# Gated recurrence with a feed-forward layer: the first FFN product with features on the partitions, and a routing test from the weights alone

### What is the reference?

```python
xn = layernorm(x)                          # x: 1 x 8192 x 512
z = sigmoid(xn @ W_z + b_z)                # fast and slow halves, 512 features together
ht = xn @ W_h + b_h
h = scan(h[t] = (1 - z[t]) * h[t-1] + z[t] * ht[t])
attn = sigmoid(h @ W_g + b_g) * h
shared = square(relu(xn @ Ws1)) @ Ws2      # 512 -> 256 -> 512
top_vals, top_idx = top_k(xn @ Wr, 2)      # 8 experts
prob = trunc(softmax(top_vals) as one-hot rows)   # nonzero only where a weight is exactly 1
routed = sum_e prob[:, e] * (square(relu(xn @ W1[e])) @ W2[e])
out = x + attn + shared + routed
```

### Which lines change?

The first FFN product is made like the others, with features on the partitions and 512 tokens as columns, in two blocks instead of four, and without the router's columns. Its result needs no transposes: ScalarE and VectorE make the high and low parts from SBUF. The logits, the two largest values and the gaps are no longer computed per token. In their place the last tile takes the distances between all pairs of router columns (and a share of their norms), sums them over the partitions with one matmul and compares the largest with a constant; the general path computes the logits itself where it runs. The products use six banks in turn, and the waits that free them and the order around the products follow. The router weights are loaded last, alone.

```diff
-    NPJ = 5
-    PU = 4 * K + SB
+    NPJ = 6
+    PU = 4 * K + KF
+    SAFE_DIST = 16.5 * 16.5 / D
+    NORM_SHARE = 1.0 / 64.0
...
-            def turned_hi_part(t, f):
-                act.wait_ge(turned, KF * t + f + 1)
-                act.activation(hidT_hi[:, f, :], tp[f][:, :], ACT.Copy).then_inc(turned_hi, 1)
+            def hid_hi_part(t, f):
+                act.wait_ge(hid_ready, KF * t + f + 1)
+                act.activation(hidT_hi[:, f, :], hid[:, f, :], ACT.Copy).then_inc(hid_hi_ready, 1)
...
-                for s in range(SB):
-                    act.wait_ge(products_done, PU * t + FFN1 + s + 1)
-                    reached(act, hid_ready, SB * t + s - 1)
-                    act.activation(relu[:, s % 2, :], pj_bank(FFN1 + s)[:, 0:F], ACT.Relu).then_inc(relu_ready, 1)
-                    if s == 1:
+                for f in range(KF):
+                    act.wait_ge(products_done, PU * t + FFN1 + f + 1)
+                    reached(act, hid_ready, KF * t - KF + f + 1)
+                    act.activation(relu[:, f, :], pj_bank(FFN1 + f)[:, :], ACT.Relu).then_inc(relu_ready, 1)
+                    if f == 0:
                         hi_part(t, K - 1)
+                for f in range(KF):
+                    hid_hi_part(t, f)
...
-            def turned_lo_part(t, f):
+            def hid_lo_part(t, f):
+                dve.wait_ge(hid_hi_ready, KF * t + f + 1)
+                dve.tensor_tensor(hidT_lo[:, f, :], hid[:, f, :], hidT_hi[:, f, :].bitcast(F32),
+                                  ALU.subtract).then_inc(hid_lo_ready, 1)
...
+            def routing_bound():      # last tile, in place of the next tile's statistics
+                dve.wait_ge(w_loaded["r"], 16)
+                dve.tensor_tensor(pair[:, :, :, 0:NE], wr_i, wr_j, ALU.subtract).then_inc(bound_step, 1)
+                dve.tensor_scalar(pair[:, :, :, NE], wr_in[:, :, :], NORM_SHARE, None, ALU.mult).then_inc(bound_step, 1)
+                dve.tensor_tensor(pair_sq[:, :, :, :], pair[:, :, :, :], pair[:, :, :, :], ALU.mult).then_inc(bound_step, 1)
+                dve.tensor_reduce(dist[:, :], pair_sq[...], AX_X, ALU.add).then_inc(bound_step, 1)
+            def routing_flag():       # last tile, after its hid
+                dve.wait_ge(dist_summed, 1)
+                dve.tensor_reduce(far[:, :], tp[0][0:1, 0:NE * (NE + 1)], AX_X, ALU.max).then_inc(bound_step, 1)
+                dve.tensor_scalar(safe[:, :], far[:, :], SAFE_DIST, None, ALU.is_lt).then_inc(bound_step, 1)
+                dve.tensor_scalar(flag[:, :], safe[:, :], -1.0, 1.0, ALU.mult, ALU.add).then_inc(flag_ready, 1)
...
-                for s in range(SB):
-                    bank = pj_bank(FFN1 + s)
-                    dve.wait_ge(relu_ready, SB * t + s + 1)
-                    dve.tensor_copy(logits[...], bank[:, F:F + NE]...)
-                    dve.max(top8[:, s, :], bank[:, F:F + NE]).then_inc(top8_ready, 1)
-                    dve.tensor_tensor(hid[:, s, :], bank[:, 0:F], relu[:, s % 2, :], ALU.mult).then_inc(hid_ready, 1)
-                    if s == 1:
+                for f in range(KF):
+                    dve.wait_ge(relu_ready, KF * t + f + 1)
+                    dve.tensor_tensor(hid[:, f, :], pj_bank(FFN1 + f)[:, :], relu[:, f, :], ALU.mult).then_inc(hid_ready, 1)
+                    if f == 0:
                         lo_part(t, K - 1)
...
-                next_x((0, 1), ())
+                next_x((0,), ())
                 for f in range(KF):
-                    turned_lo_part(t, f)
+                    hid_lo_part(t, f)
+                next_x((1,), ())
...
-                for s in range(SB):
-                    tok = slice(s * P, (s + 1) * P)
-                    three(pj_bank(FFN1 + s)[:, 0:F + NE],
-                          [(xT_hi[:, k, tok], xT_lo[:, k, tok], w1_hi[:, k, :], w1_lo[:, k, :]) for k in range(K)],
+                for f in range(KF):
+                    three(pj_bank(FFN1 + f)[:, :],
+                          [(columns(w1_hi, k, f), columns(w1_lo, k, f), xT_hi[:, k, :], xT_lo[:, k, :]) for k in range(K)],
                           ).then_inc(products_done, 1)
+                if last:
+                    pe.wait_ge(bound_step, 4)
+                    pe.matmul(tp[0][0:1, 0:NE * (NE + 1)], ones[:, :], dist[:, :], start=True, stop=True).then_inc(dist_summed, 1)
...
                 gate_product(0)
-                for f in range(KF):
-                    turn_hid(t, f)
                 gate_product(1)
+                pe.wait_ge(hid_lo_ready, KF * t + KF)
                 out_product(0)
                 gate_product(2)
                 out_product(1)
                 gate_product(3)
                 out_product(2)
                 out_product(3)
```

More of the change, by code:

```diff
@@ L52, in minlstm_gated_moe_kernel @@
     assert D == NQ * P and K == NQ
-    NPJ = 5
-    PU = 4 * K + SB
+    NPJ = 6
+    PU = 4 * K + KF
+    ROUTED_GAP = -16.635532
+    SAFE_DIST = 16.5 * 16.5 / D
+    NORM_SHARE = 1.0 / 64.0
     x_v = x.rearrange("a (b p) d -> p (a b) d", p=P)
@@ L75, in minlstm_gated_moe_kernel @@
         wg_hi, wg_lo = sb("wg_hi", [P, K, D], F32R), sb("wg_lo", [P, K, D], F32R)
-        w1_hi, w1_lo = sb("w1_hi", [P, K, F + NE], F32R), sb("w1_lo", [P, K, F + NE], F32R)
+        w1_hi, w1_lo = sb("w1_hi", [P, K, F], F32R), sb("w1_lo", [P, K, F], F32R)
         w2_hi, w2_lo = sb("w2_hi", [P, KF, D], F32R), sb("w2_lo", [P, KF, D], F32R)
         wz_in, w2_in = sb("wz_in", [P, K, D])[:, :, :], sb("w2_in", [P, KF, D])[:, :, :]
-        wr_in = sb("wr_in", [P, K, NE])[:, :, :]
+        wr_in = sb("wr_in", [P, K, NE])
         x_tok = sb("x_tok", [P, SB, D])
@@ L99, in minlstm_gated_moe_kernel @@
         gate = sb("gate", [P, K, TOK])
-        relu = sb("relu", [P, 2, F])
-        hid = sb("hid", [P, SB, F])
+        relu = sb("relu", [P, KF, TOK])
+        hid = sb("hid", [P, KF, TOK])
         hidT_hi, hidT_lo = sb("hidT_hi", [P, KF, TOK], F32R), sb("hidT_lo", [P, KF, TOK], F32R)
@@ L106, in minlstm_gated_moe_kernel @@
         wh_in = y[:, :, :].rearrange("p (k a) b -> p k (a b)", k=K)
-        w1_in = hid[:, :, :]
+        fb_hid = hid[:, :, :].rearrange("p a (s f) -> p (a s) f", f=F)
+        fb_relu_out = relu[:, 0, 0:F]
+        w1_in = fb_hid
         bias = sb("bias", [P, 3 * K])
@@ L112, in minlstm_gated_moe_kernel @@
         ones = sb("ones", [P, 1])
[L113 to L120, removed]
+        pair = sb("pair", [P, K, NE, NE + 1])
+        pair_sq = sb("pair_sq", [P, K, NE, NE + 1])
+        dist = sb("dist", [P, NE * (NE + 1)])
+        far, safe = sb("far", [1, 1]), sb("safe", [1, 1])
+        fb_logits, fb_top8 = sb("fb_logits", [P, SB, NE]), sb("fb_top8", [P, SB, 8])
+        fb_gap, fb_is_one = sb("fb_gap", [P, SB]), sb("fb_is_one", [P, SB])
+        fb_prob = sb("fb_prob", [P, SB, NE])
         flag = sb("flag", [1, 1], I32)
-        prob = xT[:, 0, :].rearrange("p (b e) -> p b e", e=NE)
         pj = [ctx.enter_context(nc.psum_tensor(f"pj{i}", [P, TOK], F32)) for i in range(NPJ)]
@@ L130, in minlstm_gated_moe_kernel @@
         bias_loaded = sem("bias_loaded")
-        W = ["zf", "hf", "zs", "hs", "w1", "g", "w2"]
+        W = ["zf", "hf", "zs", "hs", "w1", "g", "w2", "r"]
         w_loaded = {n: sem(f"w_loaded_{n}") for n in W}
@@ L141, in minlstm_gated_moe_kernel @@
             sem(n) for n in ("xn_ready", "xT_ready", "xT_hi_ready", "xT_lo_ready"))
-        turned, turned_hi, turned_lo = sem("turned"), sem("turned_hi"), sem("turned_lo")
+        hid_hi_ready, hid_lo_ready = sem("hid_hi_ready"), sem("hid_lo_ready")
         products_done = sem("products_done")
@@ L146, in minlstm_gated_moe_kernel @@
         h_hi_ready, h_lo_ready = sem("h_hi_ready"), sem("h_lo_ready")
-        relu_ready, top8_ready, hid_ready = sem("relu_ready"), sem("top8_ready"), sem("hid_ready")
-        top2_kept = sem("top2_kept")
+        relu_ready, hid_ready = sem("relu_ready"), sem("hid_ready")
         gate_ready, gated_ready = sem("gate_ready"), sem("gated_ready")
@@ L151, in minlstm_gated_moe_kernel @@
             sem(n) for n in ("sum_ready", "y_turned", "y_ready", "y_stored"))
-        gap_ready, expo_ready, route_step = sem("gap_ready"), sem("expo_ready"), sem("route_step")
-        counted, flag_ready = sem("counted"), sem("flag_ready")
+        bound_step, dist_summed, flag_ready = sem("bound_step"), sem("dist_summed"), sem("flag_ready")
         Z_H, FFN1 = 0, 2 * K
-        GATE = [12, 13, 15, 17]
-        OUT = [14, 16, 18, 19]
-        FFN1_DONE = FFN1 + SB
+        GATE = [10, 11, 13, 15]
+        OUT = [12, 14, 16, 17]
+        FFN1_DONE = FFN1 + KF
         def pj_bank(u):
@@ L186, in minlstm_gated_moe_kernel @@
             sem(n) for n in ("fb_hid_turned", "fb_hidT_ready", "fb_y_done", "fb_y_added"))
-        fb_route = sem("fb_route")
+        fb_routed, fb_route = sem("fb_routed"), sem("fb_route")
         fb_w1, fb_w2 = wz_in[:, :, 0:F], w2_in[:, :, :]
@@ L236, in _ @@
             load_rows(sp, w1_in, w_s1, w_loaded["w1"])
```

(132 more changed lines are left out.)

7 lines of the change are left out of this document (removed).

### What does the profiler show before the change?

The page is one execution under the profiler, slowest core; times in us unless marked ns, Lnnn a source line. Parts: engine busy times, 40 slices in busy tenths (PEclk is TensorE's granted clock), DMA queues, the critical chain, the costliest instruction groups (busy, mean ns, idle before and its releaser), DMA issues.

```text
span 772.0 us, 11336 instructions
## 1 busy us (share of the span) xinstructions
PE 750.2 (97%) x3648; PEld 622.1 (81%) x3648; DVE 643.9 (83%) x1227; ACT 301.3 (39%) x667; POOL 40.5 (5%) x38
## 2 busy tenths in 40 slices
PE   6989999999999999999999999999999999999993
PEld 6777888888888888888888888888888888888882
DVE  6698798997979889798897979899797998979646
ACT  5742534324343342534324243432435334253231
POOL 6520000000000000000000000000000000000000
PEclk9989999999999999999999999999999999999998
DMA  9800605114060320506023060511406032040202
GB/s 313 178 1 0 164 1 124 42 40 123 0 163 0 96 67 12 151 0 163 0 62 101 0 163 0 119 44 32 131 0 163 0 85 78 7 102 0 54 1 56
DMA packets 79071, 54.75 MB, mean 71 GB/s; under 512 B 2768, under 2 KB 70352, under 8 KB 78928
## 3 DMA queue, kind: packets, MB, share of 16 engines
q1 hardware_dynamic: 78896, 54.55, 27.4%
q0 software_dynamic: 160, 0.01, 0.0%
HBM read 37.77 MB, written 16.78 MB: 71 GB/s over the span
## 4 chain that ended last, share of the span: by engine, by line
PE 94%; DVE 3%; DMA 1%; ACT 1%; issue 0%; SPq 0%; DVEq 0%
PE pj L631 92%; PE tp L642 2%; DMA wz_in<-in_L_attn_W_zf_dram 1%; ACT wz_hi L321 1%; DVE xn L424 1%; DVE y L508 0%; DVE y L514 0%; DVE mean_rstd_all L414 0%; DVE wz_lo L549 0%; DVE h L468 0%; DVE gate L502 0%; SPq L229 0%; DVE gate L497 0%; ACT gate L375 0%; DVE h_lo L446 0%
## 5 line engine op out<-in xcount | busy, mean ns | idle before, releaser
L349 ACT ACTIVATE z<-pj,bias 128x512 f32<-128x512 f32 x64 | 44.1, 689 | 170.9 <-PE pj L631 168.2
L457 DVE SCALAR_TENSOR_TENSOR zh<-pj,bias,z 128x512 f32<-128x512 f32 x64 | 47.9, 748 | 71.1 <-PE pj L631 60.8
L631 PE MATMUL pj<-h_hi,wg_hi 128*128 128x512 f32 x256 | 103.5, 404 | 3.4 <-DVE h_lo L446 3.0
L375 ACT ACTIVATE gate<-pj,bias 128x512 f32<-128x512 f32 x64 | 44.0, 688 | 160.8 <-PE pj L631 160.8
L631 PE MATMUL pj<-xT_hi,wz_hi 128*128 128x512 f32 x256 | 101.4, 396 | 3.9 <-DVE xT_lo L436 3.9
L631 PE MATMUL pj<-h_hi,wg_lo 128*128 128x512 f32 x256 | 101.6, 397 | 0.0
L631 PE MATMUL pj<-h_lo,wg_hi 128*128 128x512 f32 x256 | 101.6, 397 | 0.0
L631 PE MATMUL pj<-xT_lo,wz_hi 128*128 128x512 f32 x256 | 101.6, 397 | 0.0
L631 PE MATMUL pj<-xT_hi,wz_lo 128*128 128x512 f32 x256 | 101.4, 396 | 0.0
L631 PE MATMUL pj<-xT_hi,wh_hi 128*128 128x512 f32 x256 | 101.0, 395 | 0.1
L631 PE MATMUL pj<-xT_lo,wh_hi 128*128 128x512 f32 x256 | 100.9, 394 | 0.0
(11 more groups left out here) (88 smaller groups left out, 1350.5 us busy)
## 6 DMA issues: line engine op xcount, KB each, us to landing
x_q<-in_L_attn_x_dram SPq DMA_DIRECT2D x64, 256.0 KB, 5.0
out_dram<-y SPq DMA_DIRECT2D x64, 256.0 KB, 4.5
x_tok<-in_L_attn_x_dram SPq DMA_DIRECT2D x15, 1024.0 KB, 7.5
x_tok<-in_L_attn_x_dram SPq DMA_DIRECT2D x4, 256.0 KB, 3.6
gate<-in_L_attn_W_g_dram SPq DMA_DIRECT2D x1, 1024.0 KB, 8.0
wz_in<-in_L_attn_W_zf_dram SPq DMA_DIRECT2D x1, 512.0 KB, 5.5
wz_in<-in_L_attn_W_zs_dram SPq DMA_DIRECT2D x1, 512.0 KB, 6.7
y<-in_L_attn_W_hf_dram SPq DMA_DIRECT2D x1, 512.0 KB, 7.5
```

The lines of the kernel that those rows point to most:

```text
L349: act.activation(z[:, c % 2, :], u[:, :], ACT.Sigmoid, bias=bias[:, c:c + 1]).then_inc(z_a_ready, 1)
L375: act.activation(gate[:, m, :], pj_bank(GATE[m])[:, :], ACT.Sigmoid, bias=bias[:, 2 * K + m:2 * K + m + 1]).then_inc(gate_ready, 1)
L457: dve.scalar_tensor_tensor(zh[:, c % 2, :], pj_bank(Z_H + 2 * c + 1)[:, :], bias[:, K + c:K + c + 1], z[:, c % 2, :], ALU.add, ALU.mult).t ...
L631: mm = pe.matmul(dst, st, mv, start=(i == 0 and j == 0), stop=end)
```

### What were the times without the change?

| what | value |
|---|---|
| median of 3 executions | 774.07 us (773.11 to 774.87) |
| span of the profiled execution | 772.0 us (its own time is not among the three) |
| TensorE busy | 750.2 us, 97%, 3648 matmuls |
| TensorE weight loads | 622.1 us, 81% |
| VectorE busy | 643.9 us, 83% |
| ScalarE busy | 301.3 us, 39% |
| mean granted TensorE clock | 0.989 |
| the chain that ended last | TensorE 94%: L631 92%, L642 2% |

### What did the forecast say?

TensorE was taken to bound the kernel, never waiting in steady tiles. 15 x 1.11 + 1.5 - 0.3 = 17.9 us, so 774.1 - 17.9 = 756.2 us, range 753.5 to 759.0.

### What happened to the run time?

New time over old: 0.9762, so faster.

The changed kernel takes 755.26 us (median of 4 executions, 753.55 to 756.18) against 773.71 us for the kernel before (4 executions, 773.11 to 774.87). The ratio is 0.9762, 95% interval 0.9745 to 0.9778: faster by 18.5 us. The profiled execution took 755.72 us, with a span of 753.8 us.

The account below looks back on a forecast made before the run.

Parts of the forecast that it names:

- TensorE bounds the kernel: Steady tiles: TensorE never waits, one tile repeats every 45.92 us; the new period is 44.8 us if no other engine limits.
- Eight transposes, 0.87 us a tile: TensorE, each tile: the eight transposes of hid take 0.87 us, and the change takes them out.
- 24 matmuls of 512 columns for 48 of 264: First FFN product, each tile: 48 matmuls in 5.84 us become 24 wide ones in 5.60 us, another 0.24 us.
- VectorE and ScalarE keep up: Steady tiles: hidT_lo 1.7 us ahead of its use, last xT_lo 1.1 us; VectorE loses more than 1 us of work.
- The sixth bank loosens waits that cost nothing: PSUM banks of the products: the spare bank loosens only waits that cost nothing; no saving counted.
- Tile 0 gains 1.5 us: First tile: last h_lo about 0.35 us sooner, transposes of 1.71 us at the lower clock go, some comes back: 1.5 us.
- The last tile pays 0.3 us for the bound: Last tile: gains 1.11 us like the others and pays some 0.3 us for the bound's matmul.
- The tail is the same chain of adds, transposes and stores: After the last matmul: same chain as before, with the flag off it; no saving counted.

### Why the time fell, and where the prediction held

The main cause, shown by a run: the eight 128 x 128 transposes of the hidden values took 0.87 us of every tile on TensorE, which never waits between the first tile and the last. The period of a tile went from 45.92 to 44.80 us. With eight transposes of a constant put back into the changed kernel, the period was 45.68 us and the time 770.16 us, against 755.26 us for the change and about 773.8 us for the kernel before. The other 0.24 us of the period is the first FFN product, which went from 5.84 to 5.60 us.

The prediction was 756.2 us, in a range of 753.5 to 759.0; the measured time is 755.26 us. The large terms were right for the reason given. That the sum came so close is in part luck among the small ones: of the 18.2 us between the two spans the first tile gave 2.07 us (forecast 1.5) and the tail 0.46 us (forecast nothing), and a slower load at the start took 0.73 us back (not forecast). Its steps:

- TensorE bounds the kernel, so its removed time is the saving: held. Between the first tile and the last, TensorE has no wait in either kernel, and the 14 middle tiles give 15.68 us of the 18.2 us by which the spans differ.
- Eight transposes, 0.87 us a tile: held, and shown by putting them back.
- 24 matmuls of 512 columns for 48 of 264, 0.24 us a tile: the size held (5.84 to 5.60 us), as both prices stood in the trace. What lies behind it was not in the prediction. Leaving the router's eight columns out of the kernel before brought the 48 down to 5.65 us. Making the new product in halves brought it to 5.45 us. So the missing router columns give 0.19 us, making the weights the stationary operand (the one that the weight load puts in place) and x the moving one another 0.20 us, and the widening to 512 columns costs 0.15 us of that again. The middle term is a difference of two kernels that also differ in the banks used.
- VectorE and ScalarE keep up: held, with the slack that was forecast. The low part of the hidden values ended 1.9 us ahead of its use (forecast 1.7), the last low part of the next x 1.1 us ahead (forecast 1.1). With the copies and maxima put back on VectorE the time was 755.87 us and the period 44.80 us, so VectorE's relief is no part of the gain. It was also smaller than forecast, 0.68 us a tile from start to start instead of more than 1 us.
- The sixth bank loosens waits that cost nothing: held. With five banks the time was 755.79 us and no wait for a bank appears.
- Tile 0 gains 1.5 us, with the last h_lo (the low part of the scan's result) 0.35 us sooner: the earlier h_lo held, the size of the term did not. From the end of VectorE's copy of the means, which both chains have, to the end of the wait for h_lo the kernel before took 8.08 us (43.84 to 51.92) and the changed kernel 7.71 us (45.11 to 52.82), 0.37 us less. This was outweighed by the stretch ahead of it, where the first 96 matmuls took 25.11 us instead of 24.46, so that from the first product to the end of the wait 0.17 us was lost. Behind the wait the tile gained 2.24 us. The granted clock there is 0.50 between 52 and 58 us in the kernel before, after TensorE's wait of 3.0 us, and 0.59 between 52 and 56 us in the changed kernel, after one of 3.4 us. At 0.2333 us a matmul and 0.87 us for the transposes the rest of the tile would have taken 15.57 us before and 14.70 us after; it took 18.54 and 16.30. So 0.87 us came from the transposes and 1.37 us from a shorter low-clock stretch. The runs do not tie this to the change. The table behind this list has all seven profiles: the stretch is short in the kernel before without the router's columns, which has the transposes, and long with VectorE's small operations put back, which has none. Executions of one kernel differ in the same way: the kernel before took 771.54 to 771.91 us where its mean granted clock was 0.992, and 773.86 to 775.21 us where it was 0.986.
- The last tile pays 0.3 us for the bound: it gained 0.72 us instead of 1.12, so the bound's matmul cost 0.40 us.
- The tail is the same chain of adds, transposes and stores, so no term for it: it gave 0.46 us. In the kernel before the work for the routing flag stands behind the last output sum in the chain that ended last (764.28 to 765.28 us); the changed kernel does it earlier. From the last output sum to the end the kernel before and the same without the router's columns took 7.7 us, the changed kernel and the four variants of it 7.3 us.

The low clock in the first tile of all seven profiles, one execution each (the third column is the time from the end of the wait for the last h_lo to the next tile, less the same at the full clock):

| kernel | granted clock, 16 to 22 us | time lost behind the wait |
|---|---|---|
| before | 0.72 | 2.97 |
| changed, transposes put back | 0.72 | 2.76 |
| changed, VectorE's small operations put back | 0.61 | 2.58 |
| changed | 0.50 | 1.60 |
| changed, five banks | 0.51 | 1.43 |
| changed, hidden product in halves | 0.50 | 1.66 |
| before, without the router's columns | 0.50 | 1.55 |

The kernels with the lower clock at the start lose less behind the wait. The 0.65 us of the changed kernel's first 96 matmuls lies in that first stretch: its first 12 took 5.25 us (16.61 to 21.86) against 4.55 us (15.88 to 20.43). What decides between the two courses is open.

The windows of the kernel before and the changed kernel, from which the clock is read (window, its length, busy time of the engines with instructions, and PEclk, the third number from the end); first the kernel before:

```profile
40.00:52.00 12.00, 8.60 (x60) 7.59 (x58) 12.00 (x31) 3.93 (x9) 3.69 (x1) 0.97 0.01 1
52.00:58.00 6.00, 6.00 (x18) 4.99 (x19) 5.67 (x12) 2.40 (x4) 0.00 (x0) 0.50 0.00 0
58.00:64.00 6.00, 6.00 (x27) 4.77 (x26) 3.68 (x6) 1.55 (x3) 0.00 (x0) 0.99 0.00 0
```

and the changed kernel:

```profile
40.00:52.00 12.00, 9.43 (x41) 7.16 (x39) 12.00 (x23) 4.85 (x7) 4.19 (x2) 1.00 0.00 1
52.00:56.00 4.00, 3.18 (x8) 2.51 (x9) 4.00 (x7) 2.47 (x4) 0.00 (x0) 0.59 0.00 0
56.00:62.00 6.00, 6.00 (x27) 4.85 (x26) 5.66 (x8) 1.21 (x2) 0.00 (x0) 0.99 0.01 3
```

0.50 is the lower of TensorE's two levels, 1.2 GHz. Here it comes after TensorE stood idle for 3 us, and the engine is back at 2.4 GHz about 6 us after it resumed in the kernel before and about 3 us after in the changed one. From 100 to 700 us the granted clock is 1.00 in both.

### What carries over to other kernels?

When one engine's chain has no waits, price a change by the start-to-start distance of that engine's instructions, and then look only for the two or three results of other engines that have the least slack at their use. A layout that gives the next product its operand as it is needed removes transposes from the engine that is the limit; here that was about three quarters of the gain, while a spare bank and a relieved VectorE gave nothing. The cost of a matmul is not strictly proportional to its columns, so a new width or a swap of the operands is worth one run of its own. Compare kernels by the period of their steady tiles where the change is small: executions of the kernel before spread from 771.54 to 775.21 us, the shorter ones with the higher mean granted clock.

### What did the runs show of the hardware?

Start to start at the full clock, with a weight load for every matmul: 0.2333 us for 512 columns, 0.1217 us for 264, 0.1177 us for 256 with x stationary, 0.1135 us for 256 with the weights stationary. With the weights stationary two of 256 columns are thus cheaper than one of 512 by 0.006 us. The kernel with the hidden product in halves has the shortest period, 44.64 us, and the lowest median, 753.19 us, though its executions (752.67 to 754.63) overlap with those of the changed kernel (753.55 to 756.18). Why two halves cost less is open.

At the lower clock the matmuls of 512 columns follow each other at 0.427 us: in the changed kernel's first tile three begin at 53.42, 53.84 and 54.27. The Trainium skill, "TensorE: Matmul & The Clock Gate", section "Wait — 56ns, not 53.3ns?", gives 426.7 ns cold, and the trace agrees. The same section gives 215.7 ns at the full clock for back-to-back matmuls of 512 columns; these kernels show 233.3 ns, so here the measurement decides.

In the first tile a VectorE copy of 8 columns takes 2.85 us, where the 14 later ones take 0.15 us each. It lies in the chain that ended last, ahead of the last h_lo. In the changed kernel GpSimd and VectorE run there side by side:

```profile
41.54 3.54 POOL L298 TENSOR_TENSOR w_lo<-w_in,w_hi 128x1024 fp32r<-128x1024 f32 x1 [0.89 <-ACT w_hi L319]
```

```profile
42.26 2.85 DVE L406 COPY mean_rstd_all<-mean_rstd 128x8 f32<-128x8 f32 x1
...
45.02 1.10 DVE L416 TENSOR_SCALAR xn<-x_q,mean_rstd_q 128x128 f32<-128x128 f32 x4
```

The copy ends at 45.11, the GpSimd subtraction at 45.08. In the kernel before they end at 43.84 and 43.81, and in the five other profiles the copy ends 0.03 us behind the subtraction too. Seven times 0.03 us fits a copy that waits for the other engine's instruction to end; no run took the subtraction away, so it is not shown. The Trainium skill, "SBUF — State Buffer", section "SBUF: two separate sides", describes a port pair that the two engines share and that one of them holds for a whole instruction, and these seven traces agree with it.
